# Router, shared expert and the scatter of routed rows of a first layer put into one block, with x laid out on the host by rows and by columns

### Which function is being tuned?

```python
xf = x.reshape(-1, C)                                    # 2048 x 256
shared = jax.nn.silu(xf @ w1) * (xf @ w3) @ w2           # 256 -> 512 -> 256
s = jax.nn.sigmoid((jnp.concatenate([xf, tf], axis=-1) @ router_W))   # tf: the condition of the row's batch
sel_scores = s + router_bias
_, topk_idx = jax.lax.top_k(sel_scores, K)               # 2 of 8 experts
s_sel = jnp.take_along_axis(s, topk_idx, axis=1)
denom = s_sel.sum(axis=1, keepdims=True)
gates = jnp.where(denom > 1e-09, s_sel / (denom + 1e-09), 1.0 / K)
...
h = jax.nn.gelu(jnp.einsum('nc,ech->enh', xf, W1e), approximate=False)
y = jnp.einsum('enh,ehc->enc', h, W2e)
routed = jnp.einsum('ne,enc->nc', combine, y)
return (shared + routed) / (N_SHARED + K)
...
x = x + attn(cond(x, cond_1024))
x = x + ffn(cond2(cond_1024, x))
```

### What was edited?

`router_front`, `route` and `shared_expert` become one function, `front`, with one block. The host hands over x twice more: as `x_rows` (128 x 16 x 256) and transposed as `xT` (128 x 2 x 2048), so that TensorE transposes nothing. Loads are issued by SyncE and by ScalarE. TensorE forms the logits, runs two upper steps of the shared expert, counts rows, and goes on with the expert; each lower product comes behind the first upper step of the next group, and its loops are written out. VectorE puts its parts of the routing between the gates of the first group. GpSimd scatters once the places are known. The first routed weights are loaded once the slots' owners are known.

```diff
-def router_front(nc, d, t):
+def front(nc, d, t, prefetch):
...
         @block.sync
         def _(sp):
...
+            def x_group(g):
+                cols = slice(g * GT * P, (g + 1) * GT * P)
+                sp.dma_start(xT[:, :, cols], d["xT"][:, :, cols]).then_inc(xT_in[g], 16)
+
+            sp.dma_start(rw[:], d["router_W"].rearrange("(k p) n -> p k n", p=P)).then_inc(small_in, 16)
+            x_group(0)
+            x_group(1)
+            sp.dma_start(w1[:], d["w1"].rearrange("(k p) n -> p k n", p=P)).then_inc(w_in[0], 16)
+            sp.dma_start(w3[:], d["w3"].rearrange("(k p) n -> p k n", p=P)).then_inc(w_in[1], 16)
+            sp.dma_start(w2[:], d["w2"].rearrange("(k p) n -> p k n", p=P)).then_inc(w_in[2], 16)
+            sp.wait_ge(owner_ready, 1)
+            prefetch(sp)
...
         @block.gpsimd
         def _(pool):
             nc.gpsimd.memset(t["zero"][:], 0.0).then_inc(zeroed, 1)
...
+            pool.wait_ge(cleared, 16)
+            pool.wait_ge(x_in, 16)
+            pool.wait_ge(places_ready, 1)
             for tt in range(NT):
                 for k in range(2):
                     pool.indirect_dma_start(d["rows1"], bass.IndirectOffsetOnAxis(t["a_row"][:, k, tt:tt + 1], 0),
@@ -238,171 +153,206 @@
 
...
         def _(pe):
-            pe.wait_ge(t["weights_in"], 48)
...
+            def logits_of(g):
+                pe.wait_ge(xT_in[g], 16)
+                for tt in range(g * GT, (g + 1) * GT):
+                    for k in range(KC):
+                        last = nc.tensor.matmul(rp_t[:, tt, :], xT[:, k, tt * P:(tt + 1) * P], rw[:, k, :],
+                                                start=(k == 0), stop=(k == KC - 1))
+                return last
+
+            def up(g, c):
+                if g or c >= 2:
+                    pe.wait_ge(hT_ready, g * C + c - 1)
+                for w, arrived, o in ((w1, w_in[0], hp), (w3, w_in[1], gp)):
+                    pe.wait_ge(arrived, 16)
+                    for k in range(KC):
+                        last = nc.tensor.matmul(o[:, c % 2, :], w[:, k, c * P:(c + 1) * P],
+                                                xT[:, k, g * GT * P:(g + 1) * GT * P], start=(k == 0), stop=(k == KC - 1))
+                last.then_inc(h_ready, 1)
+
+            def down(g):
+                pe.wait_ge(w_in[2], 16)
+                if g:
+                    pe.wait_ge(y_out, g)
+                pe.wait_ge(hT_ready, (g + 1) * C)
+                for tt in range(GT):
+                    for c in range(C):
+                        last = nc.tensor.matmul(yp[:, tt, :], hT[:, c, tt * P:(tt + 1) * P], w2[:, c, :],
                                                 start=(c == 0), stop=(c == C - 1))
                 last.then_inc(y_ready, 1)
 
+            pe.wait_ge(small_in, 32)
+            pe.wait_ge(cond_ready, 1)
+            for b in range(B):
+                for k in range(KC):
+                    nc.tensor.matmul(cond_p[:, b, :], cond_rep[:, k, b, :], rw[:, KC + k, :], start=(k == 0), stop=(k == KC - 1))
+            for g in range(NG):
+                last = logits_of(g)
+            last.then_inc(logits_done, 1)
+            up(0, 0)
+            up(0, 1)
+            pe.wait_ge(both_ready, 1)
+            flat = both[:].rearrange("p t e -> p (t e)")
+            nc.tensor.matmul(cp[:, 0:WIDTH], t["before"][:], flat, start=True, stop=True)
+            nc.tensor.matmul(cp[:, WIDTH:2 * WIDTH], t["ones"][:], flat, start=True, stop=True).then_inc(counts_ready, 1)
+            for g in range(NG):
+                for c in range(C):
+                    if g or c >= 2:
+                        up(g, c)
+                    if g and c == 0:
+                        down(g - 1)
+            down(NG - 1)
+
...
         @block.scalar
         def _(act):
...
+            def x_group(g):
+                cols = slice(g * GT * P, (g + 1) * GT * P)
+                act.dma_start(xT[:, :, cols], d["xT"][:, :, cols]).then_inc(xT_in[g], 16)
+
+            with nc.allow_non_contiguous_dma(reason="512 condition values, once"):
+                for b in range(B):
+                    act.dma_start(cond_col[:, :, b], d["cond"][b].rearrange("(k p) -> p k", p=P)).then_inc(cond_in, 16)
+            act.dma_start(bias_rep[:], d["router_bias"].unsqueeze(0).to_broadcast([P, E1])).then_inc(small_in, 16)
+            x_group(2)
+            x_group(3)
+            act.dma_start(t["x_tok"][:], d["x_rows"]).then_inc(x_in, 16)
+            act.wait_ge(zeroed, 1)
+            act.dma_start(d["rows1"].rearrange("(s p) c -> p s c", p=P),
+                          t["zero"][:].unsqueeze(1).to_broadcast([P, S1, D])).then_inc(cleared, 16)
+            act.wait_ge(cond_in, 32)
+            for k in range(KC):
+                for b in range(B):
+                    last = nc.scalar.activation(cond_rep[:, k, b, :], cond_col[:, k, b:b + 1].to_broadcast([P, P]), ACT.Copy)
+            last.then_inc(cond_ready, 1)
+            act.wait_ge(summed, 1)
+            nc.scalar.activation(score[:], logits[:], ACT.Sigmoid).then_inc(score_ready, 1)
+            for n in range(NG * C):
+                act.wait_ge(h_ready, n + 1)
+                if n >= 2:
+                    act.wait_ge(hT_ready, n - 1)
+                nc.scalar.activation(sig[:, n % 2, :], hp[:, n % 2, :], ACT.Sigmoid).then_inc(sig_ready, 1)
 
         @block.vector
         def _(dve):
             steps = [0]
 
             def link(ins):
-
                 steps[0] += 1
                 ins.then_inc(step_done, 1)
                 dve.wait_ge(step_done, steps[0])
...
+            def gated(g, c):
+                n = g * C + c
+                dve.wait_ge(sig_ready, n + 1)
+                nc.vector.tensor_tensor(gate[:, c % 2, :], sig[:, c % 2, :], hp[:, c % 2, :], ALU.mult).then_inc(gate_ready, 1)
+                dve.wait_ge(gate_ready, n + 1)
+                if c == 0 and g:
+                    dve.wait_ge(y_ready, g)
+                nc.vector.tensor_tensor(hT[:, c, :], gate[:, c % 2, :], gp[:, c % 2, :], ALU.mult).then_inc(hT_ready, 1)
+
+            def shared_rows(g):
+                dve.wait_ge(y_ready, g + 1)
+                nc.vector.tensor_copy(t["acc"][:, g * GT:(g + 1) * GT, :], yp[:]).then_inc(y_out, 1)
+
+            def scores():
+                dve.wait_ge(logits_done, 1)
...
+            def raw_gates():
+                for k in range(2):
+                    link(nc.vector.tensor_tensor(prod[:], onehot[:, k], score[:], ALU.mult))
+                    link(nc.vector.tensor_reduce(t["a_gate"][:, k, :], prod[:], AX.X, ALU.add))
...
+            def running_counts():
+                dve.wait_ge(counts_ready, 1)
...
+            def rows_of_tokens(now, at):
+                link(nc.vector.tensor_tensor(rank[:], run[:, now], total_p, ALU.subtract))
...
+                dve.sem_inc(places_ready, 1)
+
+            def owners(at):
...
+            def gates():
+                g = t["a_gate"]
...
+
+            scores()
+            choose(0)
+            choose(1)
...
+            gated(0, 0)
+            now, at = running_counts()
+            gated(0, 1)
+            rows_of_tokens(now, at)
+            gated(0, 2)
+            owners(at)
+            gated(0, 3)
+            raw_gates()
+            gated(1, 0)
+            gates()
+            shared_rows(0)
+            for g in range(1, NG):
+                for c in range(1, C):
+                    gated(g, c)
+                if g + 1 < NG:
+                    gated(g + 1, 0)
+                shared_rows(g)
...
-            router_front(nc, d, t)
+        with nc.sbuf_tensor("zero", [P, D], F32) as zero:
+            t["zero"] = zero
...
-                                          for b in range(RING1 - 1)])
+                front(nc, d, t, lambda sp: [load_weights(nc, sp, t, bufs, "a_", b, b, d["W1e"], None, d["W2e"], None)
+                                            for b in range(RING1 - 1)])
...
+        if short == "x":
+            rows = a.reshape(NT, P, D).transpose(1, 0, 2)
+            columns = a.reshape(N, KC, P).transpose(2, 1, 0)
+            for extra, laid in (("x_rows", rows), ("xT", columns)):
+                arrays[f"in_{extra}"] = np.ascontiguousarray(laid)
+                dram[extra] = nc.dram_tensor(f"in_{extra}", laid.shape, mybir.dt.from_np(a.dtype), kind="ExternalInput").ap()
```

More of the change, by code:

```diff
@@ L181, in shared_expert @@
         C = HS // P
-        w1, w3, w2 = t["w1"], t["w3"], t["w2"]
+        WIDTH = NT * E1
+        FULL = [P, NT, E1]
+        xT, w1, w3, w2 = (sb(n, shape) for n, shape in (
+            ("xT", [P, KC, N]), ("w1", [P, KC, HS]), ("w3", [P, KC, HS]), ("w2", [P, HS // P, D])))
+        rw = sb("rw", [P, 2 * KC, E1])
+        cond_col, cond_rep = sb("cond_col", [P, KC, B]), sb("cond_rep", [P, KC, B, P])
+        bias_rep, cond_part = sb("bias_rep", [P, E1]), sb("cond_part", [P, B, E1])
+        logits, score, sel = sb("logits", FULL), sb("score", FULL), sb("sel", FULL)
@@ new lines, in front @@
```

(225 more changed lines are left out.)

13 lines of the change are left out of this document (removed).

### What does the profiler show before the change?

One profiled execution on the slowest core, in us unless ns is written; L12 is line 12 of the kernel. 1 busy time (PEld: TensorE's weight loads), 2 busy tenths in 40 slices (PEclk: granted clock), 3 DMA queues, 4 the chain that ended last, 5 costly groups with the idle time before them and its releaser, 6 DMA issues.

```text
span 1002.4 us, 15243 instructions
## 1 busy us (share of the span) xinstructions
PE 855.2 (85%) x4837; PEld 692.4 (69%) x4837; DVE 398.5 (40%) x1174; ACT 318.1 (32%) x847; POOL 256.0 (26%) x487
## 2 busy tenths in 40 slices
PE   6499989982599989899998783699999999999990
PEld 5355569871244455677777663699999999999990
DVE  0523324333776455777777846011111111111115
ACT  2011112210122245566665427132323223232320
POOL 1078102227510020222223220122222232322210
PEclk9999979995788989999999975799999999999995
DMA  7261039984200020000000002899999999999947
GB/s 260 101 243 63 0 93 336 348 293 125 76 26 1 0 65 1 1 6 11 12 11 17 12 9 77 325 354 336 342 350 333 356 332 357 334 348 334 339 167 262
DMA packets 76108, 176.82 MB, mean 176 GB/s; under 512 B 17967, under 2 KB 46978, under 8 KB 64034
## 3 DMA queue, kind: packets, MB, share of 16 engines
q1 hardware_dynamic: 64146, 148.38, 41.4%
q0 software_dynamic: 9744, 25.84, 7.4%
q10 hardware_dynamic: 2176, 2.10, 0.6%
HBM read 151.51 MB, written 24.77 MB: 176 GB/s over the span
## 4 chain that ended last, share of the span: by engine, by line
PE 43%; DVE 6%; ACT 6%; DMA 4%; issue 3%; POOL 1%; SPq 1%; DVEq 0%; POOLq 0%; ACTq 0%
PE b_yp L533 16%; PE b_hp L524 16%; PE wkv_pm L1165 4%; DMA b_xr<-tokens,b_token 2%; DVE wkv_A L1576 2%; PE wkv_pa L1187 2%; ACT wkv_rp L1384 2%; PE b_tp L513 1%; ACT wkv_left L1436 1%; PE wkv_pz L1202 1%; ACT wkv_yn L1422 1%; PE wkv_pf L1224 1%; PE wkv_py L1247 1%; DMA both<-picked 1%; ACT wkv_rfull L1431 1%
## 5 line engine op out<-in xcount | busy, mean ns | idle before, releaser
L563 ACT ACTIVATE b_hT<-b_hp,b_ba 128x128 f32<-128x128 f32 x376 | 102.3, 383 | 244.8 <-PE b_hp L524 244.8
L524 PEld LDWEIGHTS b_hp<-b_xT,b_wa 128*128 128x128 f32 x1504 | 176.5, 193 | 4.1 <-issue 1.8
L524 PE MATMUL b_hp<-b_xT,b_wa 128*128 128x128 f32 x1504 | 177.0, 276 | 1.2 <-DVE b_xT L574 1.2
L533 PE MATMUL b_yp<-b_wb,b_hT 128*128 128x256 f32 x752 | 169.9, 379 | 0.0
L533 PEld LDWEIGHTS b_yp<-b_wb,b_hT 128*128 128x128 f32 x752 | 139.3, 190 | 17.0
L624 POOL DMA_INDIRECT picked<-b_yo,b_dest x47 | 46.7, 994 | 248.9 <-DVE b_token L593 223.4
L574 DVE COPY b_xT<-b_tp 128x256 f32<-128x256 f32 x47 | 20.0, 425 | 160.6 <-PE b_tp L513 160.6
L583 DVE TENSOR_TENSOR b_yo<-b_yp,b_bb 128x256 f32<-128x256 f32 x47 | 20.0, 425 | 146.7 <-PE b_yp L533 146.7
L1165 PE MATMUL wkv_pm<-span,rate 128*128 128x512 f32 x128 | 62.4, 618 | 3.4 <-ACT wkv_right L1366 2.0
L1576 DVE COPY_PREDICATED wkv_A<-pick,wkv_pa 128x256 f32<-128x256 int32 x80 | 44.1, 551 | 41.4 <-PE wkv_pa L1187 39.2
L630 POOL DMA_INDIRECT b_xr<-tokens,b_token x47 | 45.6, 970 | 45.2 <-DVE b_token L593 31.2
(11 more groups left out here) (301 smaller groups left out, 1310.7 us busy)
## 6 DMA issues: line engine op xcount, KB each, us to landing
b_wa<-in_W SPq DMA_DIRECT2D x47, 1024.0 KB
b_wb<-in_W SPq DMA_DIRECT2D x47, 1024.0 KB
a_wa<-in_W1e SPq DMA_DIRECT2D x39, 256.0 KB, 3.6
a_wb<-in_W2e SPq DMA_DIRECT2D x39, 256.0 KB, 4.5
b_bb<-in_b SPq DMA_DIRECT2D x47, 128.0 KB
rows<-zero SPq DMA_DIRECT2D x1, 4992.0 KB, 22.0
a_xr<-rows SPq DMA_DIRECT2D x39, 128.0 KB, 4.1
outs<-a_yo POOLq DMA_DIRECT2D x39, 128.0 KB, 4.2
```

The costliest lines, as they stand in the source:

```text
L524: last = nc.tensor.matmul(hp[b % 2][:, c // 4, c % 4, :], wa[b][:, k, c * P:(c + 1) * P], xT[b][:, k, :], start=(k == 0), stop=(k == KC - 1))
L533: last = nc.tensor.matmul(yp[b % 2][:, 0:D], hT[b][:, c, :], wb[b][:, c, :], start=(c == 0), stop=(c == C - 1))
L563: last = nc.scalar.activation(hT[b][:, c, :], hp[b % 2][:, c // 4, c % 4, :], ACT.Relu, bias=ba[b][:, c:c + 1])
```

### What were the times without the change?

| | us |
|---|---|
| median of 3 runs | 1001.05 (998.41 to 1002.56) |
| the profiled execution, its own time | 1004.06 |
| its span in the trace | 1002.4 |
| TensorE busy in the span | 855.2 (85%) |
| VectorE, ScalarE, GpSimd busy | 398.5, 318.1, 256.0 |
| mean granted clock of TensorE, as a share of full speed | 0.929 |

### What was expected?

TensorE was taken to set the pace until the routed slots, through logits, routing and expert in a row; 10 + 12.6 - 7 = 15.6 us off 1001.05 gave about 985.5 us, range 978 to 993.

### Did it help?

Faster: a run takes 1.1% less time than it did.

The kernel after took 991.15 us (median of 4 runs, 989.02 to 991.62), the kernel before 1001.8 us beside it (998.41 to 1005.3). The ratio is 0.9888, with a 95% interval of 0.9853 to 0.9924: about 11 us less, between 8 and 15. The span of the profiled execution went from 1002.4 to 990.0 us.

The account below looks back on a forecast made before the run.

Parts of the forecast that it names:

- The logits were to end 10 us earlier: Front: without 7.8 us of transposes and about a third of the window's waits, logits end near 28, not 38.0 us.
- 12.6 us of routing were to go under the expert: Between logits and shared expert: the routing stage, 38.0 to 50.6 us, moves under the expert, 12.6 us less.
- The two terms together: Up to the expert's start: 10 us from the logits' earlier end and 12.6 us of routing hidden under the expert.
- 7 us of waits were to come back: Shared expert: TensorE waits 5 us in the first group and 2 us at the last lower product.
- The first group's term: Expert's first group: VectorE's 8.68 us of routing alternates with pairs of multiplications, costing TensorE 5 us of waits.
- The transfers that ScalarE issues were not to hold the logits for long: Start: ScalarE issues transfers before copying the condition; the costliest takes 1.13 us to issue, so little delay.
- If the gaps dropped TensorE's granted clock to half: Expert's first group: 20.7 us takes twice as long, kernel ends near 1006 us; strongest way to slower (slower: 0.04).
- The scatter was to start a little earlier: Beside the shared expert: the scatter starts a little earlier than before and still ends ahead of the expert.
- Sum: Whole kernel: 10 + 12.6 - 7 = 15.6 us less than 1001.05 us.
- Nothing behind the expert was to change: Routed slots and everything after the shared expert: no change.

Follow-up runs that it names:

- the second one: The kernel after, unchanged, measured again on the chip of the other follow-up kernels against the kernel before: 991.7 us, ratio 0.9897 (0.9861 to 0.9934).

### Why the prediction came out as it did

The prediction was 985.5 us, 15.6 us less than before, with a range of 978 to 993. The kernel took 991.15 us, faster and within the range. The main cause of the gain is that the routing lies under the shared expert. Before, TensorE had 1.22 us of work in the 15.59 us between the last logits and the first matmul of the expert; after, the expert starts at once, and pays 4.84 us for it. With this overlap alone undone, the routed slots started 10.8 us later, and the kernel took 999.56 us, 0.9978 (0.995 to 1.0005) of the time before. The host's columns of x are the second cause: alone, in the old order of stages, they made the kernel 0.992 (0.9886 to 0.9953) of the time before, with the slots 7.8 us earlier.

- The logits were to end 10 us earlier, near 28. They ended at 28.30 us, but the gain was 3.64 us. The step that failed is the end of the logits before: 38.0 us was the edge of a chosen window, and not of a stage. The logits had ended at 31.94 us; 20.53 of the 21.25 us in which TensorE was busy in that window lie ahead of this, and most of its idle time, 5.34 us, was already a wait of the routing. That 28 was met all the same is luck: with the host's columns alone, in the old order of stages, the logits ended at 24.80 us, and in the new block TensorE's first product begins 3.5 us later than in that kernel (12.81 against 9.27), which the sum had put at nothing.
- 12.6 us of routing were to go under the expert. The mechanism was right and the size was off by the same mistake at both edges, 38.0 and 50.6 us. The routing lay between 31.94 and 47.53 us, 15.59 us with 12.07 us of work for VectorE instead of 8.68, and the window's last 3.07 us belonged to the expert. All of the 15.59 us between the logits and the expert are gone. The two terms together promised 22.6 us up to the expert's start, and 19.37 came (28.16 instead of 47.53).
- 7 us of waits were to come back, 5 in the first group and 2 at the end. The expert became 4.84 us longer. The waits were 1.53 and 0.82 us in the first group and 2.22 us at the last lower product. The first group's term was estimated at twice its size. VectorE had chosen the experts at 33.47 us, and TensorE came to the matmuls that need the choice only at 37.24: in 8.90 us from the end of the logits TensorE did not wait once.
- The transfers that ScalarE issues were not to hold the logits for long. The new block held them. The step that failed took the price of one issue, 1.13 us; ScalarE's seven took 5.8 us, until 10.4 us. A table load of 1.28 us and the condition's copies came behind them, the copies ended at 12.67 us, and TensorE started at 12.81. But TensorE also waits for the bias before its first product, and the bias, issued at 5.61 us, took 6.4 us to land where it took 3.0 before, so it landed near 12.0. With only SyncE issuing and the condition's product placed late, the logits started when the bias had landed, at 9.27 us, and ended 3.5 us earlier. By these rows the late copies have about 0.7 of the 3.5 us and the later landing of the loads, the bias last among those awaited, the rest; this is an estimate, as no run moved one of them alone. The Trainium skill (DMA: Bandwidth & Descriptors, Issuing engines are not separate DMA queues) says that transfers of all issuing engines run on the same 16 DMA engines and interleave, so that a second issuing engine saves only the time of issuing; the later landing, 6.4 us, agrees. Whether the order of the issues or the other transfers on the DMA engines made the bias late was not separated.
- If the gaps dropped TensorE's granted clock to half, the kernel was to end near 1006 us. It did not happen: the granted clock reads 1.00 from 10 us to the end of the expert, and the upper products behind the two waits took 1.98 us, where later ones take 1.88.
- The scatter was to start a little earlier and end ahead of the expert. It started at 46.75 instead of 47.96 us, with its last part at 86.4 us, ahead of the expert's end at 118.89.
- Sum: in the front the terms gave 15.6 us and the traces 14.72 us. The total is close because errors offset each other: the gain up to the expert's start was put 3.2 us too high, and the time that comes back in the expert 2.2 us too high.
- Nothing behind the expert was to change. No code there did. But the medians fell by only 10.65 us, and 10.3 to 11.2 by the ratios of two comparisons, so up to 4 us of the front's 14.72 do not show at the end; the interval of the second one (0.9861 to 0.9934 of 1002.2 us, a gain of 6.6 to 13.9 us) leaves the 14.72 out. The stretch behind the front took 860.1 to 867.5 us in five traces, with the two extremes from the same kernel, so a part of that size in a single trace is chance. Whether the change also costs some 2 to 4 us there in the mean stays open: the mean granted clock of nine runs of the kernel after was 0.926, and of 19 runs of the kernel before 0.930, but no run here shows what would bring that about.

### What carries over to other kernels?

A serial stretch in which one engine computes small things and the engine of the big matmuls waits can be hidden under independent matmuls, for the larger part, if its steps are placed between the short steps that feed those matmuls; here a stretch of 15.59 us went, and the matmuls above it took 4.84 us more. Before a gain is added up from stretches, cut them where the stage's last instruction ends, by the timeline, since a window's round edge moves time from one stage to its neighbour. When loads are shared out over two issuing engines, keep what the first matmul needs ahead of everything else on its engine: here copies of 0.91 us waited behind transfers that the scatter needed some 35 us later (it began at 46.75). And do not let the first matmul wait for a load that it does not read: the bias, which VectorE adds to the scores at 29.28 us, counts on the same semaphore as the router's weights and landed near 12.0 us, while the weights, issued at 4.52 us, took 2.3 us. What a kernel without these two waits would gain was not measured.

### What did the runs show of the hardware?

The first matmuls of the expert took twice as long as the later ones, although the granted clock reads 1.00 throughout: four records of the upper step took 3.76 us at first and 1.88 us from 33.80 us on in the kernel after, and 3.49 to 3.77 us at first in the four other traces. It comes after the logits without any pause as well as after 8 to 9 us of waiting. The two matmuls that count rows took 0.79 and 0.63 us for two records each where they stand ahead of the expert, and 0.38 and 0.39 us in the kernel after, where they follow its first two upper steps. The logits' own records, with 8 columns each, took 13.8 to 14.0 us for 64 in every kernel, whether transposes lay between them or not. None of the runs was made to find the reason.
